# Attention and mixture-of-experts kernel: the sum over heads with the roles of its two operands exchanged, and the bias as two one-row products

## The edit

In `add_heads` the context products become the stationary operand, one tile of 128 tokens at a time, and the head matrices the moving one. The sum comes out with tokens on the partitions, so the copy to `attn_t` and the two transposes go. The bias, which ScalarE added in that copy, becomes two products of a row of ones with the high and the low part of `bo`, ahead of each tile's heads. VectorE's addition to `xall` reads the first half of the PSUM bank and waits for the products alone.

```diff
             def add_heads(heads):
-                for h in heads:
-                    last = three(acc[:, 0:GT], b_hi[:, h, :], b_lo[:, h, :], r_hi[:, h, :],
-                                 r_lo[:, h, :], start=(h == 0), stop=(h == HEADS - 1))
+                for k in range(2):
+                    into, tile = acc[:, k * P:(k + 1) * P], slice(k * P, (k + 1) * P)
+                    nc.tensor.matmul(into, ones_row[:], bo_hi[:], start=True, stop=False)
+                    nc.tensor.matmul(into, ones_row[:], bo_lo[:], start=False, stop=False)
+                    for h in heads:
+                        last = three(into, r_hi[:, h, tile], r_lo[:, h, tile], b_hi[:, h, :], b_lo[:, h, :],
+                                     start=False, stop=(h == HEADS - 1))
                 if heads[-1] == HEADS - 1:
                     last.then_inc(attn_done, 1)
-
-            def turn_attn(group, into):
-                pe.wait_ge(attn_copied, group + 1)
-                for k in range(2):
-                    last = nc.tensor.transpose(into[:, k * P:(k + 1) * P], attn_t[:, k * P:(k + 1) * P], ident[:])
-                last.then_inc(attn_turned, 1)
...
             def sum_heads(group):
                 pe.wait_ge(r_lo_made, 8 * group + 8)
-                at_least(pe, attn_copied, group)
+                pe.wait_ge(ones_made, 1)
+                pe.wait_ge(bo_lo_made, 1)
                 at_least(pe, x2_made, group)
                 add_heads(range(HEADS))
...
-            def attn_out(group):
-                act.wait_ge(attn_done, group + 1)
-                at_least(act, attn_turned, group)
-                nc.scalar.activation(attn_t[:], acc[:, 0:GT], ACT.Identity, bias=bo_col[:, 0:1]
-                                     ).then_inc(attn_copied, 1)
...
             act.wait_ge(small_in, 32)
+            copy(bo_hi[:], bo_row[:]).then_inc(bo_hi_made, 1)
+            copy(ones_row[:], quarter_of[0:1, 0:1].to_broadcast([1, P])).then_inc(ones_made, 1)
...
             def add_attn(group, src):
-                dve.wait_ge(attn_turned, group + 1)
+                dve.wait_ge(attn_done, group + 1)
...
+            dve.wait_ge(bo_hi_made, 1)
+            sub(bo_lo[:], bo_row[:], bo_hi[:]).then_inc(bo_lo_made, 1)
...
-                add_attn(group - 1, acc[:, GT:2 * GT])
+                add_attn(group - 1, acc[:, 0:GT])
```

More of the change, by code:

```diff
@@ L88, in xattn_moe_kernel @@
         xn2_second = sb("xn2_second", [P, 4, P])
-        attn_t = sb("attn_t", [P, GT])
         m_hi = sb("m_hi", [P, HEADS, P], F32R)
@@ L104, in xattn_moe_kernel @@
         quarter_of = sb("quarter_of", [4, P], BF16)
-        bo_col = sb("bo_col", [P, 1])
+        bo_row = sb("bo_row", [1, P])
+        bo_hi = sb("bo_hi", [1, P], F32R)
+        bo_lo = sb("bo_lo", [1, P], F32R)
+        ones_row = sb("ones_row", [1, P], F32R)
         gw_t = sb("gw_t", [P, EXPERTS])
@@ L213, in xattn_moe_kernel @@
         pv_done, r_hi_made, r_lo_made = sem("pv_done"), sem("r_hi_made"), sem("r_lo_made")
-        attn_done, attn_copied, attn_turned, x2_made = sem("attn_done"), sem("attn_copied"), sem("attn_turned"), sem("x2_made")
+        attn_done, x2_made, bo_hi_made, ones_made, bo_lo_made = sem("attn_done"), sem("x2_made"), sem("bo_hi_made"), sem("ones_made"), sem("bo_lo_made")
         ffn_hi_made, ffn_lo_made = sem("ffn_hi_made"), sem("ffn_lo_made")
@@ L278, in _ @@
             sp.dma_start(xall[:, 4:8, :], x[:, 4:8, :]).then_inc(x_rest_in, 16)
-            sp.dma_start(bo_col[:], bo.rearrange("(d a) -> d a", a=1)).then_inc(small_in, 16)
+            sp.dma_start(bo_row[:], bo.rearrange("(a d) -> a d", a=1)).then_inc(small_in, 16)
             sp.dma_start(gw_t[:], gate_t).then_inc(small_in, 16)
@@ L729, in frame @@
                 project_keys(1 - parity, 7, key_bank[7])
-                turn_attn(group - 1, acc[:, GT:2 * GT])
                 pe.wait_ge(xt_landed[1 - parity], 16 * (i + parity + 1))
@@ L817, in quad_body @@
                         sum_heads(GROUPS - 1)
-                    if first and n == 2:
-                        turn_attn(GROUPS - 1, acc[:, GT:2 * GT])
                     if n >= LAG:
@@ L971, in frame @@
                     weight_high(0)
-                attn_out(group - 1)
                 r_high(group, 0, (0, 1))
@@ L1059, in quad_body @@
                         x2_high(1, 1, x2_bank)
-                        attn_out(GROUPS - 1)
                     if n == 8 and ahead == 2:
@@ L1427, in quad_body @@
                     if n == 2 and isinstance(quad, int) and quad == 0:
-                        add_attn(GROUPS - 1, acc[:, GT:2 * GT])
+                        add_attn(GROUPS - 1, acc[:, 0:GT])
                     if n in late_groups:
```

## The program it belongs to

```python
# x, ctx: (64, 64, 128); 16 heads of 64
def attention(query, key, value, mask, Wq, Wk, Wv, Wo, bo):
    q, k, v = query @ Wq.T, key @ Wk.T, value @ Wv.T        # then split into heads
    weights = softmax(q k^T / 8 + mask + causal)
    out = (weights @ v).reshape(batch, seq, 16 * 64)
    return out @ Wo.T + bo
x = x + attention(layernorm(x), ctx, ctx, ...)
x = x + mixture_of_experts(layernorm(x))                    # 16 experts and a shared one
```

## Baseline

| what | before |
|---|---|
| median of 2 runs | 490.05 us |
| the profiled execution's own time | 488.26 us |
| its span | 486.5 us |
| TensorE matmuls (PE) busy | 461.8 us, 95% |
| TensorE weight loads (PEld) busy | 366.2 us, 75% |
| VectorE (DVE) busy | 380.0 us, 78% |
| ScalarE (ACT) busy | 325.7 us, 67% |
| GpSimd (POOL) busy | 368.3 us, 76% |
| granted TensorE clock, mean | 0.996 of full speed |

### Its profile

One profiled execution on the slowest core, in us unless ns is written; L12 is line 12 of the kernel. 1 busy time (PEld: TensorE's weight loads), 2 busy tenths in 40 slices (PEclk: granted clock), 3 DMA queues, 4 the chain that ended last, 5 costly groups with the idle time before them and its releaser, 6 DMA issues.

```text
span 486.5 us, 11111 instructions
## 1 busy us (share of the span) xinstructions
PE 461.8 (95%) x3401; PEld 366.2 (75%) x3401; DVE 380.0 (78%) x917; ACT 325.7 (67%) x600; POOL 368.3 (76%) x377
## 2 busy tenths in 40 slices
PE   7988999999999999999999997898999999999995
PEld 4756688788788778779778856676877878878883
DVE  5598888888888988988988867749877777577754
ACT  3667766866866776686686867646676766666653
POOL 4458778778878777876976877478787777877894
PEclk9999999999999999999999998999999999999999
DMA  8041011001001101101100300052242624325241
GB/s 279 3 172 46 3 33 34 22 12 32 23 9 32 32 0 32 32 0 32 32 0 11 138 1 2 3 174 77 101 124 76 181 67 146 101 99 163 65 166 44
DMA packets 20750, 31.64 MB, mean 65 GB/s; under 512 B 3636, under 2 KB 9844, under 8 KB 20596
## 3 DMA queue, kind: packets, MB, share of 16 engines
q1 hardware_dynamic: 19856, 29.77, 19.5%
q10 hardware_dynamic: 868, 1.54, 1.0%
HBM read 28.95 MB, written 2.36 MB: 64 GB/s over the span
## 4 chain that ended last, share of the span: by engine, by line
PE 56%; POOL 16%; issue 9%; DVE 8%; ACT 5%; DMA 4%; SPq 1%; ACTq 0%; POOLq 0%; DVEq 0%
PE bank L536 14%; PE bank L538 12%; PE bank L537 12%; POOL keys L499 11%; PE bank L585 8%; PE bank L601 7%; POOL hid_lo L504 2%; DMA keys<-routes 2%; DVE r_lo L1087 1%; DVE keys L1384 1%; ACT r_hi L849 1%; ACT probs L849 1%; DMA keys<-in_wq 1%; DVE hid_lo L1087 1%; DMA routes<-probs 1%
## 5 line engine op out<-in xcount | busy, mean ns | idle before, releaser
L499 POOL TENSOR_TENSOR keys<-keys 128x512 f32<-128x512 f32 x64 | 88.7, 1394 | 30.9 <-DVE keys L1384 24.5
L1087 DVE TENSOR_TENSOR r_lo<-bank,r_hi 128x512 fp32r<-128x512 f32 x128 | 84.4, 675 | 25.2 <-ACT r_hi L849 24.4
L430 POOL TENSOR_TENSOR hid_lo<-pt_raw,hid_hi 128x512 fp32r<-128x512 f32 x48 | 61.5, 1296 | 33.3 <-ACT hid_hi L849 33.3
L849 ACT ACTIVATE keys<-bank 128x512 f32<-128x512 f32 x128 | 75.0, 601 | 12.1 <-PE bank L538 4.8
L849 ACT ACTIVATE r_hi<-bank 128x512 fp32r<-128x512 f32 x128 | 69.1, 598 | 19.7 <-PE bank L601 19.7
L536 PE MATMUL bank<-ct_hi,m_hi 128*128 128x256 f32 x256 | 78.7, 307 | 2.6 <-DVE m_lo L1087 1.2
L536 PE MATMUL bank<-r_hi,b_hi 128*128 128x256 f32 x256 | 73.3, 286 | 3.1 <-DVE r_lo L1087 3.1
L536 PEld LDWEIGHTS bank<-ct_hi,m_hi 128*128 128x128 f32 x256 | 48.6, 190 | 34.7 <-issue 33.1
L538 PE MATMUL bank<-r_lo,b_hi 128*128 128x256 f32 x256 | 73.1, 286 | 0.0
L537 PE MATMUL bank<-r_hi,b_lo 128*128 128x256 f32 x256 | 73.1, 286 | 0.0
L537 PE MATMUL bank<-ct_hi,m_lo 128*128 128x256 f32 x256 | 72.3, 282 | 0.0
(11 more groups left out here) (157 smaller groups left out, 1120.2 us busy)
## 6 DMA issues: line engine op xcount, KB each, us to landing
keys<-routes SPq DMA_DIRECT2D x128, 128.0 KB, 3.0
ctr<-in_ctx_t SPq DMA_DIRECT2D x16, 128.0 KB, 2.2
xt<-in_x_t SPq DMA_DIRECT2D x16, 128.0 KB, 2.2
craw<-in_ctx SPq DMA_DIRECT2D x16, 128.0 KB, 2.1
out_x<-out_sb SPq DMA_DIRECT2D x8, 256.0 KB, 2.9
xall<-in_x SPq DMA_DIRECT2D x1, 1536.0 KB, 6.4
keys<-in_w_gate SPq DMA_DIRECT2D x1, 576.0 KB, 3.5
keys<-in_wq SPq DMA_DIRECT2D x2, 256.0 KB, 4.0
```

The lines of the kernel that those rows point to most:

```text
L430: nc.gpsimd.tensor_tensor(turned_part(pt_lo, r, half), turned_part(pt_raw, r, half), turned_part(pt_hi, r, half), ALU.subtract).then_inc(p ...
L499: nc.gpsimd.tensor_tensor(at, at, ring[:, n, :], ALU.mult).then_inc(scaled, 1)
L849: copy = lambda dst, src: nc.scalar.activation(dst, src, ACT.Copy)
L1087: sub = lambda dst, a, b: nc.vector.tensor_tensor(dst, a, b, ALU.subtract)
```

## Expected

TensorE alone was taken to bound the kernel where the change acts. New products 10.7 us, less 5.85 for the old and 0.3 removed, gave +4.55 us a group, times 16 = +73 us: about 563 us, range 545 to 585.

## Timing with the edit

| | before | after |
|---|---|---|
| median of 2 runs | 490.05 us | 592.6 us (592.18 and 593.02) |
| the profiled execution's own time, and its span | 488.26, 486.5 us | 592.18, 590.5 us |
| PE busy | 461.8 us | 566.6 us |
| PEld busy | 366.2 us | 463.9 us |
| DVE, ACT, POOL busy | 380.0, 325.7, 368.3 us | 379.4, 318.7, 367.9 us |

The account below looks back on a forecast made before the run.

Parts of the forecast that it names:

- The main cause: Sum over heads: 96 products with 128 moving columns replace 48 with 256; doubled weight loads, about 0.11 us each, can't hide.
- the load path might overlap loads: Sum over heads: a product costs half its former 0.12 us, kernel stays about 488 us; chance of within 2%: 0.12.
- short float32r products move at a lower rate: Sum over heads: products with few moving columns run slower than long ones, time passes 600 us; no chance of its own.
- the +73 us forecast: Whole kernel: 10.7 - 5.85 - 0.3 = +4.55 us a group, times 16.
- at 0.107 us, 100 products take 10.7 us: New sum over heads, per group: 96 head products plus four for the bias, all at one pace.
- The four bias products: New sum over heads, per group: four products for the bias, counted among the 100 at 0.107 us each.
- Removed: 0.3 us a group for the transposes: TensorE's path: two transposes, 0.22 us a group, and about 0.1 us of changing to them and back, an estimate.
- The 5.85 us taken off for the old sum: Old sum over heads, per group: 48 products with 256 moving columns, 0.12 us each, subtracted from the new sum's time.

## Review

### Why the prediction was right on the cause and wrong on the size

It forecast 563 us (545 to 585) and slower with a chance of 0.85; the kernel took 592.6 us, outside the range.

**The main cause, forecast rightly.** TensorE is the only engine on the chain in the attention frames. In a stream of float32r products with 128 stationary columns each, the weight loads start 0.11 us apart at best at 2.4 GHz. With 256 moving columns, at 0.12 us a product, the loads were hidden; with 128 the engine goes at the pace of the loads, and there are 96 instead of 48 a group. Three measurements show it. With half the stationary columns the pace went from 0.11 to 0.06 us and the kernel to 500.39 us; with half the moving columns it stayed at 0.11 us; and the kernel before, with each product merely cut in two, took 574.52 us, 85 us more than before. There a single short product, whose load could start early, came 0.06 us behind another, and the loads stayed 0.11 us apart. The Trainium skill, page "TensorE: Matmul & The Clock Gate", section "LDWEIGHTS (loading the stationary operand)", says that a load takes the number of stationary columns divided by 1.2, in ns. That is 107 ns for 128 columns, and the trace agrees with some ns on top (a pace of 0.111 us). For 64 columns it is 53 ns, and the pace of 0.060 us doesn't contradict it, but it is also the pace that 128 moving columns allow. Its section "Back-to-back issue gap" gives about 81 ns a matmul with 128 moving columns in a sustained stream; here the pace was 0.111 us, and the measurement decides for float32r.

**The rivals.** One rival was that the load path might overlap loads, so that a short product costs 0.06 us. It fell: a product can follow in 0.06 us, but the load behind it can't. The other was that short float32r products move at a lower rate. It fell with the same runs.

**The steps that missed**, which together are the difference between the +73 us forecast and the time measured:

- The low clock was not in the sum at all. TensorE waits 3.08 us for `r_lo` ahead of the last-but-one sum, before as after, and the clock falls to 1.2 GHz behind it. With 256 moving columns it was back at 2.4 GHz after 3.4 us; with 128, and 128 stationary, it stayed low through the whole sum and the products behind it, to about 406 us. Before, that sum took 7.43 us instead of 5.85 us; after, it took 21.73 us instead of 11.74 us. From the end of this sum to the first product of the experts it was 6.04 us before, with 2.4 us of waits for `r_lo` in it, and 6.39 us after, mostly at the low clock and with 1.4 us of such waits. Together this is +8.8 us. A run with the wait filled by other products took 10.9 us off the changed kernel. In the run with half the stationary columns, where 128 columns move too, the clock fell behind the same wait and was back sooner: its products start 0.11 us apart from 307.80 to 311.12 us, and 0.06 us apart again behind that.
- The step was "at 0.107 us, 100 products take 10.7 us". The 96 head products measured 0.1127 us on average (10.82 us), +8.8 us in all. One source of the 0.107 us was the slope of the loads, 0.86 ns a column, and that gives 0.110 us for 128 columns. The other was a series of eight products of the router's logits, with full loads and 16 moving columns, read as 0.10 us each from the first start to that of the next product. Its first product had started 0.12 us behind its load, later than those behind it needed to, so the eight steps held a short one. The loads themselves, eight and the one behind them, start 0.11 us apart (0.90 us for eight), as the timeline before shows:

```profile
318.21 0.98 PEld L630 LDWEIGHTS bank<-gw_t,ctr 128*128 128x128 f32 x8
...
319.11 0.19 PEld L536 LDWEIGHTS bank<-x_hi,wg_hi 128*128 128x128 f32 x1
```

- The four bias products in it were taken at the price of the others, 0.43 us a group. They cost 0.91 us, and leaving them out brought 16.6 us. From start to start the first took 0.17 and the second 0.20 us, with 0.08 us of change-over ahead of them: +7.7 us.
- "Removed: 0.3 us a group for the transposes", of which 0.1 us was a change-over that no row showed, gave nothing: +4.8 us. The transposes had stood in a wait for ScalarE's copy of `keys`, which now shows by itself: the two key products around them start 0.32 us apart without them and 0.31 us with them.
- The 5.85 us taken off for the old sum held a change-over of 0.09 us behind it that is still there: +1.4 us.

These add to 73 + 8.8 + 8.8 + 7.7 + 4.8 + 1.4 = 104.5 us. The terms are read from the two profiled executions, which are 103.9 us apart; the medians are 102.5 us apart. The 0.6 us between 104.5 and 103.9 us were not traced.

### What to carry to other kernels

Count weight loads first when a matmul's two operands are exchanged: in this kernel a float32r product cost the longer of two times, 0.11 us for a load of 128 columns or 0.12 us for 256 moving columns, and half the moving columns brought next to nothing. Transposes removed from the engine that sets the pace brought nothing here, as a wait stood at the same place; look for the wait that the removed work covers. And price a long stretch of load-bound products at both clock levels, above all one that follows a wait.

### What was not expected of the hardware

- Less work took more time. With only 64 columns moving in each product of the sum, and everything else equal, the kernel took 711.74 us against 592.6 us: the clock fell to 1.2 GHz in the middle of the sum, after 4.4 us at 0.11 us a product and with no wait ahead, and stayed there past the end of it (0.51 from 284 to 289 us). PE was busy all the time by its records (12.30 us of 12.30 us at a granted clock of 0.50). So the busy time of PE alone did not tell the level; the granted clock has to be read beside it. The Trainium skill, page "TensorE: Matmul & The Clock Gate", section "Part 1: The HAM clock gate (the "warmup" mystery)", says that the array's default is the throttled state and that activity releases it. By that rule the filler ahead of the late sum should keep the clock up, and there the trace agrees (1.00 instead of 0.51). In the run with 64 moving columns PE was busy without a gap by its records and the clock fell all the same, and there the measurement decides. Why it fell with 64 moving columns and PE busy, no run here settles.
- At the low clock the pace with 128 stationary columns was 0.213 us, whether 256, 128 or 64 columns moved. That is 256 periods of 1.2 GHz. At 2.4 GHz it was 0.111 us with 128 or 64 moving columns, 267 periods, and 0.12 us with 256.
- A one-row product is not cheap: with 128 columns stationary and one row of each used, a pair of them with its change-over took 0.45 us, as long as four full products of 128 x 128 x 128.
